# A Vision Transformer tower kernel: fewer activation table loads in the list, and a shorter start of each stage

### What does this kernel compute?

```python
h = concat([cls, patches @ conv_w + conv_b]) + pos_embed
for i in range(4):
    y = layernorm(h, ln1_w[i], ln1_b[i])
    q, k, v = heads(y @ qkv_w[i] + qkv_b[i])
    h = h + (softmax(q @ k.T * scale) @ v) @ proj_w[i] + proj_b[i]
    y = layernorm(h, ln2_w[i], ln2_b[i])
    h = h + gelu(y @ fc1_w[i] + fc1_b[i]) @ fc2_w[i] + fc2_b[i]
h = layernorm(h, norm_w, norm_b)
...
k = real(sum_n CB[c, n] * exp(Lam[c, n] * l))        # the generator of the convolution
u = layernorm(h) @ Win + bin_
h = layernorm(h + h + gelu((conv(u, k) + u * D) @ Wout + bout))
h = layernorm(h + (expert of argmax(h @ Wg + bg))(h))
```

### Which lines change?

1. After a Gelu the list is searched for the next step that needs a particular table, past steps such as `oa` and `nmt`; the table of Exp and Ln is loaded only if that step is one of the norms', softmax's or denominators'.
2. The constants are loaded by two queues, SyncE's and ScalarE's, every other one on each.
3. The generator's first turn of angles (`angles(0)`) and its weights stand ahead of VectorE's wait for `shifts_full`.
4. VectorE and GpSimd fill less of the stacked query and key tiles before the encoder; 39 memsets are counted for 37.
5. The first part of the first images of the tail has its own tile, which is loaded from the encoder's SyncE list after its loop, and the tail loads only the other two parts.

```diff
+NORM_STEPS = ("exp", "lnn", "lnz", "ln1", "ln2", "rsn", "rsz", "rs1", "rs2", "lnd", "rd")
...
+        uin_first = sb("uin_first", [P, GRP, P])
+        uin_ready = sem("uin_ready")
...
             def _(sp):
-                for t, src in loads + pre_loads:
+                for t, src in (loads + pre_loads)[0::2]:
                     sp.dma_start(t[:], src).then_inc(const_in, 16)
...
             def _(act):
+                for t, src in (loads + pre_loads)[1::2]:
+                    act.dma_start(t[:], src).then_inc(const_in, 16)
                 act.wait_ge(const_in, n_const)
...
+                def angles(m):
+
+                    for i in range(CGS):
+                        last = dve.tensor_scalar(ang[:, i, :], om_s[:, :], lim_s[:, CGS * m + i:CGS * m + i + 1], None,
+                                                 ALU.mult)
...
+                dve.tensor_tensor(cb[:, 0, :], cre_s[:, :], bm_s[:, :], ALU.mult)
...
+                angles(0)
 
                 dve.wait_ge(shifts_full, 1)
...
                 for m in range(CG // CGS):
 
-                    for i in range(CGS):
...
+                    if m >= 1:
+                        angles(m)
                     dve.wait_ge(waves, (CGS + 2) * (m + 1))
...
                 with sp.Fori(0, ITERS) as it:
                     play(At(it), BODY["SP"])
-                play(At(ITERS, last=True), LAST["SP"])
+                early = (GRP // IMG - 1) // 4 + 3 <= ITERS
+                if not early:
+                    play(At(ITERS, last=True), LAST["SP"])
+                for p in range(2):
+                    sp.wait_ge(u_out[p], shift((GRP // IMG - 1) // 4 + 3 if early else ITERS, 64, 0 if early else 64))
+                sp.dma_start(uin_first[:, :, :], u_dram[0:P, 4 * IMG:GRP + 4 * IMG, :]).then_inc(uin_ready, 16)
+                if early:
+                    play(At(ITERS, last=True), LAST["SP"])
...
+                def next_table(steps, i):
+
+                    for k in range(1, len(steps) + 1):
+                        step = steps[(i + k) % len(steps)][1][0]
+                        if step in ("gea", "geb"):
+                            return "gelu"
+                        if step in NORM_STEPS:
+                            return "norm"
...
-                            if steps[(i + 1) % len(steps)][1][0] not in ("gea", "geb"):
+                            if next_table(steps, i) == "norm":
                                 act.preload_act_table_set(NORM_SET)
...
-            def stack_rows(eng, s, p):
-                eng.memset(kst[s][p][:, :, :], 1.0).then_inc(ones_set[s][p], 1)
-                eng.wait_ge(ones_set[s][p], 1)
-                eng.memset(kst[s][p][0:ONE_ROW, :, :], 0.0).then_inc(set_up, 1)
-
             @blk.gpsimd
             def _(pool):
-                for s, p in ((0, 0), (0, 1), (1, 0)):
-                    stack_rows(pool, s, p)
+                for s in range(2):
+                    for p in range(2):
+                        pool.memset(kst[s][p][ONE_ROW:ONE_ROW + 1, :, :], 1.0).then_inc(set_up, 1)
...
-                        dve.memset(qst[s][p][:, :, :], 0.0).then_inc(set_up, 1)
                         dve.memset(vals[s][p][:, :, :, :, :], 1.0).then_inc(set_up, 1)
-                stack_rows(dve, 1, 1)
                 for p in range(2):
+                    dve.memset(qst[0][p][:, 0:2, :], 0.0).then_inc(set_up, 1)
+                    dve.memset(qst[1][p][0:ONE_ROW + 1, :, :], 0.0).then_inc(set_up, 1)
+                    dve.memset(kst[1][p][0:ONE_ROW, :, :], 0.0).then_inc(set_up, 1)
...
-                        for t, r0, rn in PARTS:
+                        for t, r0, rn in PARTS[g == 0:]:
                             sp.dma_start(uin[g % 2][t][r0:r0 + rn, :, :],
...
+                        if g == n == 0:
+                            pe.wait_ge(uin_ready, 16)
```

More of the change, by code:

```diff
@@ L32 @@
 ONE_ROW = 4 * HD
-SET_UP = 37
+SET_UP = 39
 GW = 4 * 2 * HD + HD
@@ L463, in _ @@
                 dve.tensor_tensor(pos_s[:, 0:1], pos_s[:, 0:1], clsc_s[:, 0:1], ALU.add)
+                def angles(m):
+                    for i in range(CGS):
+                        last = dve.tensor_scalar(ang[:, i, :], om_s[:, :], lim_s[:, CGS * m + i:CGS * m + i + 1], None,
+                                                 ALU.mult)
+                    then(last)
+                    then(dve.tensor_scalar(turn[:, :, :], ang[:, :, :], TURNS, MAGIC, ALU.mult, ALU.add))
+                    then(dve.tensor_scalar(turn[:, :, :], turn[:, :, :], MAGIC, None, ALU.subtract))
+                    then(dve.scalar_tensor_tensor(out=red[:, :, :], in0=turn[:, :, :], scalar=-PI2[0], in1=ang[:, :, :],
+                                                  op0=ALU.mult, op1=ALU.add))
+                    then(dve.scalar_tensor_tensor(out=red[:, :, :], in0=turn[:, :, :], scalar=-PI2[1], in1=red[:, :, :],
+                                                  op0=ALU.mult, op1=ALU.add))
+                    then(dve.scalar_tensor_tensor(out=red[:, :, :], in0=turn[:, :, :], scalar=-PI2[2], in1=red[:, :, :],
+                                                  op0=ALU.mult, op1=ALU.add))
+                    dve.tensor_scalar(red2[:, :, :], red[:, :, :], PI_BELOW, -PI_BELOW, ALU.min,
+                                      ALU.max).then_inc(reduced, 1)
+                dve.tensor_tensor(cb[:, 0, :], cre_s[:, :], bm_s[:, :], ALU.mult)
+                then(dve.tensor_tensor(cb[:, 1, :], cim_s[:, :], bm_s[:, :], ALU.mult))
+                for i in range(2):
+                    r = slice(STATE * i, STATE * (i + 1))
+                    dve.tensor_scalar(lw[r, 0, i::CHUNKS + 2], cb[r, 0, :], 1.0, None, ALU.mult)
+                    then(dve.tensor_scalar(lw[r, 1, i::CHUNKS + 2], cb[r, 1, :], -1.0, None, ALU.mult))
+                angles(0)
                 dve.wait_ge(shifts_full, 1)
@@ L499, in _ @@
                 dve.tensor_copy(fc2b_s[:, :], psD[:, 1, 260:260 + DEPTH])
[L501 to L506, removed]
-                for m in range(CG // CGS):
-                    for i in range(CGS):
[L510 to L522, removed]
+                for m in range(CG // CGS):
+                    if m >= 1:
+                        angles(m)
                     dve.wait_ge(waves, (CGS + 2) * (m + 1))
@@ L587, in build @@
             set_up = st.enter_context(nc.semaphore("set_up"))
-            ones_set = [[st.enter_context(nc.semaphore(f"ones_set{s}{p}")) for p in range(2)] for s in range(2)]
             cls_done = ssem("cls_done")
@@ L1237, in build @@
                 toep = [ssb(f"toep{t}", [tn, CHUNKS, TOK]) for t, (t0, tn) in enumerate(TILES)]
-                uin = [[ssb(f"uin{b}{t}", [tn, GRP, P]) for t, (t0, tn) in enumerate(TILES)] for b in range(2)]
+                uin = [[uin_first if b == t == 0 else ssb(f"uin{b}{t}", [tn, GRP, P])
+                        for t, (t0, tn) in enumerate(TILES)] for b in range(2)]
                 yout = [ssb(f"yout{t}", [tn, GRP, P]) for t, (t0, tn) in enumerate(TILES)]
@@ L1374, in conv @@
                         if n == 0:
-                            pe.wait_ge(uin_in[g % 2], 16 * len(PARTS) * (g // 2 + 1))
+                            pe.wait_ge(uin_in[g % 2], 16 * (len(PARTS) * (g // 2 + 1) - (g % 2 == 0)))
+                        if g == n == 0:
+                            pe.wait_ge(uin_ready, 16)
                         if g == 0 and t == 0:
```

### What does the profiler show before the change?

One profiled execution on the slowest core, in us unless ns is written; L12 is line 12 of the kernel. 1 busy time (PEld: TensorE's weight loads), 2 busy tenths in 40 slices (PEclk: granted clock), 3 DMA queues, 4 the chain that ended last, 5 costly groups with the idle time before them and its releaser, 6 DMA issues. The chain is left out here.

```text
span 6606.5 us, 133765 instructions
## 1 busy us (share of the span) xinstructions
PE 5751.7 (87%) x42444; PEld 3280.2 (50%) x42444; DVE 4263.2 (65%) x8477; ACT 5035.9 (76%) x8291; POOL 841.9 (13%) x931
## 2 busy tenths in 40 slices
PE   4898899899889898898988888988988888979877
PEld 2444444444445444444444444444444444447676
DVE  6666767666766656666767566666666676734466
ACT  3787878787878878787979687878878787845544
POOL 1000000000000000000000000000000000004567
PEclk8999999999999989999999999999999998989889
DMA  1323232322222232323232232223232323244276
GB/s 56 89 61 90 64 89 62 86 64 69 80 74 77 66 79 63 91 65 85 65 88 63 67 83 74 74 64 88 61 89 61 91 64 84 65 99 115 83 211 180
DMA packets 548811, 541.40 MB, mean 82 GB/s; under 512 B 53932, under 2 KB 518183, under 8 KB 538854
## 3 DMA queue, kind: packets, MB, share of 16 engines
q1 hardware_dynamic: 533700, 505.64, 29.0%
q0 software_dynamic: 13088, 26.26, 1.1%
q10 hardware_dynamic: 1302, 0.29, 0.0%
HBM read 370.52 MB, written 160.81 MB: 80 GB/s over the span
## 5 line engine op out<-in xcount | busy, mean ns | idle before, releaser
L1091 DVE TENSOR_REDUCE nmax<-psA 69x4 f16<-69x788 f32 (+1 forms) x2058 | 1984.7, 972 | 772.1 <-PE psA L816 723.2
L960 ACT ACTIVATE prob<-psA 69x788 f32<-69x788 f32 (+1 forms) x2064 | 1651.0, 820 | 459.6 <-PE psA L829 340.9
L829 PE MATMUL psA<-qst,kst 65*128 65x197 f16 (+1 forms) x8256 | 1053.6, 258 | 168.5 <-DMA kst<-qk_dram 55.9
L1049 POOL TENSOR_TENSOR keo<-ksp,half_s 128x394 f16<-128x394 f16 x512 | 421.1, 844 | 5275.9 <-ACT ksp L996 5275.9
L829 PEld LDWEIGHTS psA<-qst,kst 65*128 65x128 f16 (+1 forms) x8256 | 712.6, 108 | 678.8 <-issue 366.4
L848 PE MATMUL psO<-prob,vals 128*32 128x197 f32 (+1 forms) x16512 | 927.5, 343 | 12.8 <-ACT prob L960 1.9
L816 PE MATMUL psA<-keo,qsp 32*128 32x394 f16 (+1 forms) x4112 | 684.7, 348 | 100.9 <-DVE nmax L1091 48.1
L858 PE MATMUL psD<-gl,fc_s 128*128 128x394 f32 x1040 | 491.2, 602 | 215.3 <-ACT gl L1021 215.2
L816 PEld LDWEIGHTS psA<-keo,qsp 32*128 32x128 f16 (+1 forms) x4112 | 205.4, 98 | 935.0 <-issue 616.8
L848 PEld LDWEIGHTS psO<-prob,vals 128*32 128x32 f32 (+1 forms) x16512 | 440.8, 111 | 319.3 <-issue 171.0
L858 PE MATMUL psD<-sq,mean_s 128*128 128x394 f32 x1302 | 580.9, 529 | 10.8 <-ACT sq L935 10.7
(11 more groups left out here) (201 smaller groups left out, 7349.8 us busy)
## 6 DMA issues: line engine op xcount, KB each, us to landing
qst<-qk_dram SPq DMA_DIRECT2D x514, 197.0 KB, 3.5
kst<-qk_dram SPq DMA_DIRECT2D x1028, 98.5 KB, 3.3
patches<-x SPq DMA_DIRECT2D x66, 1176.0 KB, 7.0
qk_dram<-ksp SPq DMA_DIRECT2D x256, 197.0 KB, 2.6
qk_dram<-qsp SPq DMA_DIRECT2D x256, 197.0 KB, 3.1
wpk<-wp SPq DMA_DIRECT2D x106, 321.0 KB
xin<-xs_dram SPq DMA_DIRECT2D x106, 132.0 KB
ho_dram<-ho SPq DMA_DIRECT2D x68, 197.0 KB, 3.8
```

Of the source, the lines that this page charges most:

```text
L829: last = pe.matmul(psA[0:tn, m, j // 2, (j % 2) * TOK:(j % 2 + 1) * TOK], kst[s][p][0:ONE_ROW + 1, 4 * g + j, b * TOK + t0:b * TOK + t0 + tn],
L960: act.activation(prob[0:tn, n % 4, :, :].rearrange("p (a c) n -> p a c n", c=2), psA[0:tn, slot_of(at, r, ("c", p, n)), :, 0:2 * TOK].rear ...
L1049: last = pool.tensor_tensor(keo[p][:, :, e, :], ksp[p][:, 0, :].rearrange("p (b t) -> p b t", b=IMG), half_s[:, e:e + 1].unsqueeze(2).to_b ...
L1091: dve.tensor_reduce(nmax[p][0:tn, b, t, 4 * g:4 * g + 4].rearrange("p (a c) -> p a c", c=2), psA[0:tn, slot_of(at, r, ("b", p, n)), :, 0:2 ...
```

### What were the times without the change?

| | before |
|---|---|
| median of 3 runs | 6567.05 us (6566.55 to 6569.7) |
| profiled execution: its time, its span | 6608.32 us, 6606.5 us |
| TensorE matmul (PE) busy | 5751.7 us (87%) |
| ScalarE (ACT) busy | 5035.9 us (76%) |
| VectorE (DVE) busy | 4263.2 us (65%) |
| table loads at the Gelu line (L1021) | 372, 477.3 us |
| table loads after a Gelu (L1024) | 372, 477.3 us |
| mean granted TensorE clock | 0.93 of full speed |

### What did the forecast say?

The prediction took TensorE, busy 87% of the span, to bound the encoder loop. Two thirds of 325 us, 215, plus 26 us outside the loop made 240 us, so 6325 us, between 6240 and 6440.

### What happened to the run time?

| | before | after |
|---|---|---|
| median | 6566.8 us (6560.16 to 6569.7, 4 runs) | 6304.55 us (6286.18 to 6318.53, 4 runs) |
| ratio to before, 95% interval | | 0.96 (0.9574 to 0.9627) |
| profiled execution's span | 6606.5 us | 6306.4 us |
| mean granted TensorE clock | 0.93 | 0.956 |

The kernel became 262 us faster.

What follows compares the result with a forecast made beforehand.

Steps and rivals of the forecast that it cites:

- about 2.0 us go at each place: Encoder round ends: without two 1.28 us table loads before the second Gelu half, about 2.0 of TensorE's 2.18 us wait goes.
- another 0.9 us goes: Four fc2 matmuls after TensorE's gap: 2.39 us against 1.52 without one; if the gap slows them, 0.9 us more goes.
- a third of the gain comes back as new waits: Encoder loop: of 325 us that could go, part returns as waits for scores, maxima or their DMA; two thirds, 215 us, taken.
- all 112 places: Encoder loop: the pattern stands at 7 of 8 round ends of a turn, about 112 places in 16 turns.
- The 26 us at start and tail: Outside the loop: constants, angles, fills and early images together save 26 us, at stage starts where nothing hides them.
- forecast 5: Start: loading the constants on two queues takes 5 us from 16.09 us of waiting.
- forecast 7 from the angles: Start: the angles go into the 8.92 us in which VectorE waits for TensorE, saving about 7 us.
- forecast 4: Start: the shorter fills of the query and key tiles give 4 us.
- forecast 10: Tail: with a third of the images' parts there before, the first convolution's wait of 22.73 us shrinks by about 10.

### Why was the prediction right in the sum and wrong in one step?

The main cause of the gain is the pair of table loads that went from between the two Gelu halves. With the new rule for the table alone the kernel took 6326 us against 6573, 0.9613 of before (0.9593 to 0.9633), and with all of the change but that rule 6530 us, 0.9942. The forecast was 6325 us for the whole; 6304.55 was measured. That it came so near is in part luck, as the third point shows.

- **That the loads sit on the path between the rounds, and that about 2.0 us go at each place: right for the steady rounds.** A mid-loop round went from 38.52 to 36.46 us, 2.06 less. The two loads are 2 x 1.28 = 2.57 us; 0.52 came back at once, because the copy between the Gelu halves now comes early and waits that long for TensorE's attention sums. The Trainium skill (ScalarE: Activation LUTs, "Table sets: the hidden batching unit") says that cheap functions such as identity are in every set; the trace agrees, as no load stands around the copy after the change. The same page of the Trainium skill, under "What ACT_TABLE_LOAD costs", gives a drain of about 1380 ns on top of 1283 ns for a switch. No trace here shows the drain: an activation ended at 3115.08 us, the load ran from 3115.11, and the Gelu began at 3116.40.
- **That another 0.9 us goes because fc2's matmuls no longer run behind a gap: this is the step that failed.** The slowness was real and the gap was its cause: the four matmuls went from 2.39 to 1.59 us, and the value matmuls behind them, at a granted clock of 0.50 (1.2 GHz) before and 1.00 after, from 1.92 to 1.12. But the path of the round ran mainly elsewhere, from the second Gelu half over the norm load (1.28 us), the copy of the row of maxima (0.49; the maxima that go into the query stack ahead of the scores) and its DMA to the first scores. In the rounds shown it is 2.11 us from the DMA's issue to the scores before and 2.04 after, however fast TensorE is in between; after the change it stands 0.80 us at the scores. Filling the gap of the old kernel with matmuls that nobody reads, loads kept, brought the fast matmuls back (1.59 and 1.11 us) but took only 0.2 to 0.3 us off a mid-loop round (38.71 to 38.51 us by the medians) in place of 0.9; the kernel became 0.39% slower, as the fill costs 2.2 us in the one round of each turn that had no such gap to fill. Putting the row's copy ahead of the norm load, in the kernel after, took another 126 us (6178.88 us) with the same number of loads and ScalarE's busy time within 0.5%. That is what a path through the row of maxima demands, and neither TensorE's gap nor ScalarE's busy time would give it.
- **That a third of the gain comes back as new waits: two errors that offset each other.** The prediction put 325 us as the most, 2.9 us at each of 112 places, and took two thirds, 215. Without the 0.9 us the most was 112 x 2.0 = 224 us, and the rule for the table alone brought 254, 2.27 us a place. The wait for the row's DMA did appear, as the prediction said it might, but it ate mainly the 0.9 us that had hardly been there to gain. The two thirds were a guess, and that they hid the mis-sized term is luck.
- **That all 112 places, seven in a turn, count alike: not quite.** In a turn six places give 3.85, 3.13, 2.06, 2.37, 2.47 and 2.06 us. The seventh, across the loop's head, gives 0.42: a Gelu load is put in there again, so that 97 and not 112 loads before a Gelu are gone. TensorE had no wait for a Gelu half there to lose: the 88 waits in 5300 us, at some 355 us a turn, are six in a turn, and so about 96 places in the loop and not 112. Why the first two, near the turn's start, give more than the two loads' 2.57 us stays open. Part of it is spread: with the old rule put back into the kernel after, the second of these rounds took 39.52 us with the loads, and 39.81 without them. With the row's copy put ahead of the load the same two rounds gained most (61.56 to 58.60 and 39.81 to 36.21 us); in the second of them the waits for the row nearly went (32.1 us in the loop to 1.9).
- **The 26 us at start and tail: right in sum by the traces (24.6 us), each term a little off.** With all of the change but the rule for the table the kernel took 20 to 57 us less than before. The wait for the constants went from 16.09 to 13.28 us (2.8, forecast 5), the stretch from there to the fills from 72.8 to 63.9 us (8.9, forecast 7 from the angles; VectorE's wait for TensorE in it fell from 8.92 to 2.25 us, by 6.7, and the rest was not isolated), the fills from 30.1 to 25.8 us (4.2, forecast 4), and the first convolution's wait from 22.73 to 16.97 us (5.8, forecast 10). With a third of the images' parts there before, the time from the tail's first load to the first convolution went from 18.7 to 12.9 us; the other two parts and the first Toeplitz piece still come in there.

### What carries over to other kernels?

Price a load of an activation table by what stands behind it on the path, not by its engine's busy share: here ScalarE was 76% busy before and after, and the loads counted because a Gelu, a row of maxima, a DMA and the next scores hung on them in a line. When a stalled engine runs slowly behind its gap, look for what else the next step waits for before the slowness is added to the gain; if that arrives at the same instant anyway, most of the speed only turns into a wait (here 0.2 to 0.3 us of 0.9 came through). And when a table must be loaded, put every copy that needs no table, and on which another engine or a DMA waits, ahead of the load: here that alone was worth 126 us.

### What had not been expected of the hardware

A DMA of one 8-row strip of 394 half-precision numbers can set the pace of a round of some 36 us: from its issue to the first scores it takes 2.04 to 2.11 us in the rounds shown. TensorE's clock fell to 0.50 of full speed behind a stand of 2.18 us, and that cost a round of 38.8 us only 0.2 to 0.3 us. ScalarE's table loads took 1.28 us each wherever they stood, with 0.01 to 0.03 us to the instructions on either side in the rounds shown, where ScalarE waited for nothing else.
